# An attention kernel: the output product of a pair of heads moved into the middle of the next pair's turn

## The diff under test

`project_out(p)` stood at the end of turn `p`, behind score step three of pair `p + 1`. It now stands in turn `p + 1`, behind the last transposes and ahead of the value products; that of the last pair follows the loop. What depends on it moves too: the sum of a sequence is copied at the end of the next sequence's first turn, turned in its second turn into bank 1 (free there between two score steps), and added to `x` from there.

```diff
@@ ScalarE, the loop of turns
-                if n == H - 2:
-                    att_evac(b)
+                if n == 0 and b:
+                    att_evac(b - 1)
+            att_evac(B - 1)
@@ project_out
                 if pair == 0 and b:
-                    pe.wait_ge(acc_free, b)
+                    pe.wait_ge(att_read, b)
                 pe.wait_ge(y_ready, p + 1)
                 ins = mm(bank[6][:, :], w_proj[:, pair, :], y, start=(pair == 0), stop=(pair == PAIRS - 1))
@@ attention_rows
-            def attention_rows(b):
+            def attention_rows(b, to):
 
                 pe.wait_ge(att_read, b + 1)
                 for t in range(NT):
-                    last = nc.tensor.transpose(bank[6][:, tok(t)], attT[:, tok(t)], ident[:, :])
+                    last = nc.tensor.transpose(to[:, tok(t)], attT[:, tok(t)], ident[:, :])
                 last.then_inc(attT_mm, 1)
@@ TensorE, the loop of turns
                 spread_inverse(p)
                 transpose_rest(p)
-                if n == 0 and b:
-                    attention_rows(b - 1)
+                if n == 2 and b:
+                    pe.wait_ge(neg_ready, negs(p + 1, 1, 3))
+                    attention_rows(b - 1, bank[1])
                 if 2 * p >= LAST:
                     pe.wait_ge(tr_read, 5 * p + 4)
                     side_step(p, n)
+                if p:
+                    project_out(p - 1)
                 values(p)
                 if part_of(2 * p + 1) < PARTS:
                     pe.wait_ge(ib_read, p + 1)
                     project(part_of(2 * p + 1))
                 if 2 * p == NEXT_ROWS:
                     pe.wait_ge(side_read, side_done(NEXT_ROWS) + 1)
+                if n == 2 and b:
+                    pe.wait_ge(acc_free, b)
                 if ahead:
                     scores(p + 1, 2)
-                project_out(p)
                 if FIRST_GROUPS <= p + NT < GROUPS:
                     pe.wait_ge(qk_read, part_of(2 * p + 1) + 1)
                     value_group(p + NT, 7)
+
+            project_out(PAIRS_ALL - 1)
@@ VectorE, the loop of turns
-                if n == 0 and b:
-                    attention_add(b - 1)
+                if n == 2 and b:
+                    attention_add(b - 1, bank[1])
```

More of the change, by code:

```diff
@@ L1156, in feed_forward @@
                     pe.wait_ge(w1_ready, E)
-                    attention_rows(B - 1)
+                    attention_rows(B - 1, bank[6])
                 else:
@@ L1290, in scale_values, with attention_add @@
                 v.tensor_tensor(y, bank[5][:, :], inv_wide[:, :], ALU.mult).then_inc(y_ready, 1)
-            def attention_add(b):
+            def attention_add(b, from_):
                 dve.wait_ge(attT_mm, b + 1)
                 rows_b = x[:, b * NT:(b + 1) * NT, :]
-                v.tensor_tensor(rows_b, bank[6][:, :].rearrange("p (t c) -> p t c", t=NT), rows_b, ALU.add)\
+                v.tensor_tensor(rows_b, from_[:, :].rearrange("p (t c) -> p t c", t=NT), rows_b, ALU.add)\
                     .then_inc(acc_free, 1)
@@ L1514, in _ @@
                     side_end(n)
-            attention_add(B - 1)
+            attention_add(B - 1, bank[6])
             dve.wait_ge(acc_free, B)
```

## What the kernel has to compute

```python
B, T, C = x.shape                      # 4, 512, 128; H, hd = 16, 64
qkv = x @ W_attn.T + b_attn
att = jnp.einsum('bhqd,bhkd->bhqk', q, k) * (1.0 / math.sqrt(hd))
att = jnp.where(causal[None, None], att, neg_inf)
...
S_shifted = jnp.roll(S, 1, axis=-2).at[:, 0, :].set(0.0)
FF = jnp.cumsum(S_shifted, axis=-2)
att = att - FF[:, None]
...
sorted_idx = jnp.argsort(FF_mod, axis=-1)       # the 101 smallest FF of a row are kept, and the diagonal
...
att = jnp.where(keep[:, None], att, neg_inf)
y = jax.nn.softmax(att, axis=-1) @ v
y = y.transpose(0, 2, 1, 3).reshape(B, T, H * hd)
y = y @ W_proj.T + b_proj
```

```python
x = x + _L0_attn_ref(_layernorm(x), ...)
x = x + _L0_xattn_ref(_layernorm(x), ctx_768, ...)
x = x + _L0_ffn_ref(_layernorm(x), ...)
```

## Where the time went without the edit

| | before |
|---|---|
| time, median of 3 runs | 605.57 us |
| profiled execution, its time | 604.56 us |
| its span | 602.9 us |
| TensorE busy | 555.1 us (92%) |
| VectorE busy | 451.0 us (75%) |
| ScalarE busy | 356.0 us (59%) |
| GpSimd busy | 250.9 us (42%) |
| mean granted TensorE clock | 0.983 |

### Profiler output for the unedited kernel

The page is one execution under the profiler, slowest core; times in us unless marked ns, Lnnn a source line. Parts: engine busy times, 40 slices in busy tenths (PEclk is TensorE's granted clock), DMA queues, the critical chain, the costliest instruction groups (busy, mean ns, idle before and its releaser), DMA issues. The chain is left out here.

```text
span 602.9 us, 11008 instructions
## 1 busy us (share of the span) xinstructions
PE 555.1 (92%) x3320; PEld 371.2 (62%) x3320; DVE 451.0 (75%) x1628; ACT 356.0 (59%) x916; POOL 250.9 (42%) x365
## 2 busy tenths in 40 slices
PE   2899769999999999999999999998878999999994
PEld 0555545566666666666666666665555777877673
DVE  3799989999679999679999756555635748577542
ACT  1465468878878878878888877877660031311201
POOL 2447556663563443563443466557641211202000
PEclk9899979999999999999999999999988999999998
DMA  8200000000000000000000000000000000000000
GB/s 287 102 1 2 1 1 2 1 2 1 2 1 2 2 1 2 1 2 1 1 2 1 2 1 2 1 2 1 1 2 0 1 2 18 1 1 17 2 17 18
DMA packets 4426, 7.58 MB, mean 13 GB/s; under 512 B 601, under 2 KB 3193, under 8 KB 4114
## 3 DMA queue, kind: packets, MB, share of 16 engines
q1 hardware_dynamic: 4370, 6.90, 3.4%
HBM read 5.85 MB, written 1.05 MB: 11 GB/s over the span
## 5 line engine op out<-in xcount | busy, mean ns | idle before, releaser
L657 ACT ACTIVATE prob<-neg,low 128x384 f32<-128x384 f32 (+3 forms) x256 | 140.8, 555 | 20.2 <-DVE low L1277 20.2
L1235 DVE MATCH_REPLACE8 work<-best,work 128x131 f32<-128x131 f32 (+1 forms) x208 | 97.6, 481 | 0.0
L870 PE MATMUL bank<-ident,prob 128*128 128x128 f32 x640 | 87.3, 276 | 9.3 <-DVE low L1277 5.6
L1227 DVE MAX8 best<-work 128x8 f32<-128x131 f32 (+1 forms) x208 | 89.0, 485 | 4.9 <-POOL work L407 4.6
L870 PEld LDWEIGHTS bank<-ident,prob 128*128 128x128 f32 x640 | 74.9, 142 | 23.7 <-DVE low L1277 6.1
L662 ACT COPY probT<-bank 128x512 f32<-128x512 f32 x160 | 87.0, 586 | 1.4 <-PE bank L870 1.4
L390 POOL TENSOR_TENSOR qkl<-qk,qkh 128x512 fp32r<-128x512 f32 x64 | 82.1, 1284 | 11.6 <-POOLq L360 10.5
L421 POOL CAST qkh<-qk 128x512 fp32r<-128x512 f32 x64 | 39.2, 613 | 113.7 <-ACT qk L617 113.7
L849 PE MATMUL bank<-probT,VP 128*64 128x128 f32 (+3 forms) x512 | 76.6, 442 | 0.0
L1277 DVE CUSTOM_DVE_ANT_0 neg<-bank,room 128x512 f32<-128x512 f32 (+3 forms) x128 | 55.9, 484 | 24.7 <-PE bank L837 24.7
L1277 DVE CUSTOM_DVE_ANT_0 neg<-bank,bias 128x512 f32<-128x512 f32 (+3 forms) x128 | 55.6, 482 | 12.0 <-PE bank L837 9.8
(11 more groups left out here) (204 smaller groups left out, 1112.4 us busy)
## 6 DMA issues: line engine op xcount, KB each, us to landing
w<-in_w SPq DMA_DIRECT2D x1, 2048.0 KB
x<-in_x SPq DMA_DIRECT2D x4, 256.0 KB, 6.0
w_in<-in_w_in SPq DMA_DIRECT2D x1, 1024.0 KB, 5.7
out<-bias SPq DMA_DIRECT2D x4, 256.0 KB, 2.3
w_proj<-in_w_proj SPq DMA_DIRECT2D x1, 512.0 KB
w_in<-in_w_v SPq DMA_DIRECT2D x1, 512.0 KB
w<-in_w SPq DMA_DIRECT2D x1, 256.0 KB
xwq<-in_xwq SPq DMA_DIRECT2D x1, 64.0 KB
```

What stands on the lines that cost most here:

```text
L657: activation(tile(prob[h], t), tile(neg[h], t), ACT.Exp, scale=-1.0, bias=low[h][:, t:t + 1], accum_out=total[:, t, h:h + 1]).then_inc(exp ...
L870: ins = nc.tensor.transpose(to[:, first + (t - k) * P:first + (t - k + 1) * P], prob[h][:, QOFF[t] + k * P:QOFF[t] + (k + 1) * P], ident[: ...
L1227: v.max(best[:, t, :], row).then_inc(pick_own[t], 1)
L1235: v.match_replace(row, best[:, t, :], row, MARK).then_inc(pick_own[t], 1)
```

## Forecast, written ahead of the run

The prediction took a loop through VectorE and TensorE, 11.31 us in pruning turns, to bound the kernel. Its sum was 605.6 + 14.8 + 3.5 - 1.4 = 622.5 us, shaded to 621, range 612 to 627.

## Timing with the edit

Run time went up by 4.4%.

The changed kernel takes 631.22 us (median of 6 runs, 627.38 to 633.95) against 604.5 us before (median of 6; the three runs known ahead of the change gave 605.57); the ratio is 1.0441, 95% interval 1.0405 to 1.0478. It is slower, as forecast, but by 26.7 us and not by some 15, and the time lies above the range of 612 to 627.

What follows compares the result with a forecast made beforehand.

Steps and rivals of the forecast that it cites:

- Step 1: In the pair turns, a loop through VectorE and TensorE of 11.31 us, not TensorE alone, sets the turn's length.
- Step 2: Pruning turns: the loop through VectorE's pruning and score step one grows by 0.87 us, 17 times, 14.8 us.
- Step 3: Turns neither pruning nor waiting for GpSimd's inverse copy: no cost was put on them.
- the prediction's own loop: VectorE's adds and pruning, then TensorE from score step one through step three: 11.31 us, growing to about 12.2.
- Step 4: Turns waiting for GpSimd's inverse copy lie on a like loop: four counted, 3.5 us more.
- Step 5: The output product's own waits inside the loop vanish, about 1.4 us less.
- Step 6: Residual rows through bank 1, a turn later: work of the same size moves off and on, given nothing.
- Step 7: TensorE's clock: the prediction does not mention it and gives it no time.
- The other side: TensorE's throughput alone bounds the turn, VectorE's lateness is absorbed: about 603 us; a result within 1% got 0.10.

## Review

### Why the direction was right and the size too small

**The main cause.** The output product was almost free where it stood and costs nearly its whole length, in most turns 0.75 to 0.86 of its 0.87 us, where it stands now. Between score step three and the transposes of the next pair TensorE has to wait for two other engines: VectorE adds the bias, ScalarE takes two exponentials of head 0. From the first add to the transposes this takes 1.38 us, and the product and a value group filled it. With the product gone TensorE idles there in all 31 turns that have one ahead (23.5 us, against 2.8 us before), and does the product later, between other work that has no gap. The idling alone costs nothing: the first of the 31 turn lengths has the wait but no product yet, and it is 11.31 us, against 11.32 before. Two runs show both halves. With 28 of the 32 products left out, the kernel before took 604.34 us, ratio 1.000 (0.9968 to 1.0032); the changed kernel without the same products took 610.12 instead of 631.22 us.

The forecast was 621 us, within 612 to 627; the changed kernel took 631.22. The forecast's sum before rounding was 16.9 us above the kernel before, the 31 turns grew by 28.0.

**Step 1, that the turn is a loop through several engines and not TensorE's throughput: right.** Before the change TensorE was busy for 107 of 110 us, and yet 24 us of its work (28 products of 0.87 us) could be taken away for nothing.

**Step 2, the loop through VectorE's pruning passes and score step one, 17 turns at 0.87 us, 14.8 us: right in the ordinary pruning turn, and near in the sum partly by luck.** The ordinary turns went from 11.32 to 12.18 us, as forecast (12.2). The 17 turn lengths grew by 15.3 us, but only eight of them by the 0.86 us. Four, at the start of a sequence, grew by 0.42 or 0.43 us; the first, which has no product, by nothing; two by 1.3 us, where the residual's rows are now turned; and two by 2.1 us, of which 1.2 each came from a lower clock. Nor was this loop the only one that closed. With the product just behind head 0's transposes, where it no longer delays the way from score step one to step three, pruning turns took 11.86 us: 0.54 us come from the exponentials' loop already, and 0.32 us more from this one. What this loop would cost with the exponentials' loop open was not measured; no run opens that one alone.

**Step 3, that the other turns lose nothing: this step failed.** The prediction put no price on any turn without pruning, but for those that wait for GpSimd. Nine such turns grew by 7.1 us together. In seven of them (5.4 us) the reason is a wait that was overlooked: the transposes of head 0 need the exponentials of its query tile 1, whose scores come out of the last score step. The trace before had the sign of it. In a pruning turn that exponential ended at 209.20 us and the transposes started at 209.53, and seven other turns showed a short wait for it, 2.8 us in all. A loop without visible waits and with 0.1 us of slack reads like no loop at all. Its sum gives the outcome: 11.00 us is the length of a turn without pruning when its product is left out, 11.00 + 0.87 = 11.87, and such turns measured 11.86. The other two turns (1.7 us) already waited for VectorE at score step one, 1.2 us each, though they do not prune; with the product just behind head 0's transposes one took 12.84 us, as before (12.85), and the other, at a clock of 0.88, 14.43. They lie on the prediction's own loop, which it counted for pruning turns only. With the pruning passes left out of both kernels most of the cost stayed, 599.03 against 626.31 us, and 22.4 us in the turns.

**Step 4, the turns that wait for GpSimd's copy of the inverses, four at 0.87, 3.5 us: near in size.** The waits themselves shrank from 4.5 to 3.6 us, but the price was put on the length of the turns. The five that ended with such a wait grew by 5.6 us, about 1.6 of them by the lower clock in the last two. With the product just behind head 0's transposes, and so ahead of the inverses, two of the five took what they took before (12.35 and 11.53 us against 12.38 and 11.53), as a like loop would have it; the others kept 0.5 to 0.6 us.

**Step 5, the vanished waits for the product's input, 1.4 us off: right.** TensorE's waits for the scaled values `y` went from 2.2 us to the 0.8 us of the last pair. The two turns that had them, 0.7 us each, are among those that grew by 0.42 us only.

**Step 6, nothing for the residual's later way: right.** The rows are now turned through bank 1 one turn later than they were. That turn grew by 1.3 us and the one ahead of it, which turned them before, by 0.4 us only: 1.7 us for the pair each time, as for two ordinary turns. With the products left out of both kernels the later way does show, in six turns, as about 2.6 us.

**Step 7, no word of the clock.** In the profiled execution three turns had a granted clock of 0.87 and took 1.2 to 1.3 us more each, with a wait of 1.42 or 1.51 us for the exponentials in or just ahead of the slow stretch, and the last turn, at 0.86, took 0.4 us more: 4.1 us in all. That execution is the slowest of the six executions (633.95 us). How much of this is in the others was not measured; their mean clocks lie between 0.975 and 0.986, and the quickest (627.38 us) has 0.984.

So the three terms of the sum read, forecast against measured: pruning turns with the vanished waits, 13.4 against 15.3 us (12.9 at the full clock); turns that wait for GpSimd, 3.5 against 5.6 (4.0); all others, 0 against 7.1.

**The other side,** that TensorE's throughput alone bounds the turn and the time falls to 603 us, is ruled out by the run of the kernel before without products: about 581 us by that theory, 604.34 measured.

A caveat: the part of the span ahead of the turns, which the change does not touch, differs by 2 us between the two profiled executions (first transpose of the inverses at 89.0 and 91.0 us) and lies between 87.1 and 92.9 us in the other kernels. So differences between two profiles below some 3 us were taken from turn lengths and not from spans.

### What to carry to other kernels

Work that stands ahead of a wait in an in-order engine's queue may cost nothing, and its busy time in the profile does not tell; what tells is the time from the last hand-over to another engine to the point where its answer is needed, against the work issued in between. Before moving an instruction, write down every wait behind its old place, not only the one that looks critical, and check each for slack: here two loops lay within 0.3 us of each other in a turn of 11.3 us (11.32 and 11.00), and the longer one hid the other. Then go through the turns that lack the longer loop, too. If something must move, something else of its length could be put into its place; no run here tried that.

### What the runs showed of the hardware that was not expected

Leaving out 28 products, 24 us of TensorE work by an estimate of 0.87 us each, changed the time of the kernel before by a ratio of 1.000, while TensorE had been busy for 349.69 us of the 364 us between 86 and 450 us. And waits as short as 1.4 us, once per turn, were followed by a lower granted clock (0.87) in two of the first turns of the changed kernel, with transposes of 1.97 us for eight instead of 1.09, although TensorE was busy 10.51 of the 12.20 us of the turn before:

```profile
109.73 1.97 PE L871 MATMUL bank<-ident,prob 128*128 128x128 f32 x8 [1.42 <-ACT prob L657]
...
460.84 1.48 PE L871 MATMUL bank<-ident,prob 128*128 128x128 f32 x8 [1.51 <-ACT prob L657]
```

This is the changed kernel's timeline; the second line is the turn near the end. The kernel before without products had waits of 1.5 us in its early turns, and two of its first four turn lengths were 12.57 and 12.58 us, at a clock of 0.86, instead of 11.31. With the pruning passes left out the changed kernel had the same waits of 1.42 us in its early turns, and the transposes behind them took 1.09 us each time; the kernel before had no wait for the exponentials above 0.5 us and none of its 31 turn lengths was at a clock below 1.00. So such a wait alone does not settle it, and what does stays open.
